# Shifted copies of the attention probabilities: VectorE copies in place of DMAs

## The diff under test

Three VectorE copies per portion take the place of three DMAs per block. The first portion follows the copy of the third transposed group and needs the first two; the second follows the add of x of tile 3 (tile 4 in the last block) and needs all four. The copy for dx = 1 reads partitions 0 to 31 of `T` one row lower, where partitions 16 to 31 hold the same high part, and writes them to partitions 0 to 31 of `Tlow`. The copy for dx = 2 goes from partitions 32 to 47 to the same ones. The copy for dx = 0 goes from partitions 32 to 47 to 0 to 15, over what the first wrote there; it waits for that one. ScalarE issues no DMA any more.

```diff
--- before.py
+++ after.py
@@ -56,7 +56,6 @@
 FIRST_LOGITS = (0, 0, 0)
 SECOND_LOGITS = (4, 4, 5)
 TURN = ((1, 5), (1, 5), (1, 6))
-SHIFT_AFTER = (3, 3, 4)
 WT_SCALE = 256.0
 PLAIN_TOP = 16.0
 PACKED = 3
@@ -151,7 +150,7 @@
         t1_done, max_done, sub_done = sem("t1_done"), sem("max_done"), sem("sub_done")
         exp_done, soft_step, probs_ready = sem("exp_done"), sem("soft_step"), sem("probs_ready")
         t2_done, t2_copied = sem("t2_done"), sem("t2_copied")
-        low_in = [sem(f"low_in{k}") for k in range(2)]
+        shift_step, low_ready = sem("shift_step"), sem("low_ready")
         sq_done = sem("sq_done")
         tot_done, group_done, group_copied = sem("tot_done"), sem("group_done"), sem("group_copied")
         norm_done = sem("norm_done")
@@ -244,7 +243,7 @@
             sp.wait_ge(vec_setup, VEC_L2)
             for u in range(UNITS):
                 if u == 2:
-                    sp.wait_ge(low_in[0], 48)
+                    sp.wait_ge(low_ready, 2)
                 if u >= 4 and u % 2 == 0:
                     sp.wait_ge(x_in[BLOCKS + (u - 4) // 4][u // 2 % 2], 32)
                 load(1, 1, u)
@@ -473,7 +472,7 @@
                 before = not (isinstance(at, int) and at == 0)
                 k1, n1 = (k, n - 1) if n else ((k - 1) % RING, COUNT[(k - 1) % BLOCKS] - 1)
                 if n == 0:
-                    until(pe, low_in[k % 2], 48 * (RING // 2 * i + k // 2 + 1))
+                    until(pe, low_ready, 2 * (RING * i + k + 1))
                 low_taps(k, n, 0)
                 if before:
                     until(pe, gelu_done, at)
@@ -568,15 +567,6 @@
                 act.wait_ge(sub_done, 2 * m + 2)
                 nc.scalar.activation(E[:, :, :], E[:, :, :], ACT.Exp).then_inc(exp_done, 1)
 
-            def shift_probs(t, kb, buf):
-
-
-                act.wait_ge(t2_copied, T2G * (t + 1))
-                flat = T[2 * NP:3 * NP, buf, :, :].rearrange("p y x -> p (y x)")
-                n = (WINDOWS[kb] - 1) * TW
-                for dx in range(3):
-                    act.dma_start(Tlow[dx * NP:(dx + 1) * NP, buf, 0:n], flat[:, dx:n + dx]).then_inc(low_in[buf], 16)
-
             def square(k, n, at):
 
                 act.wait_ge(y_done, at + 1)
@@ -616,7 +606,6 @@
 
             exponent(0)
             take_pos(2)
-            shift_probs(0, 0, 0)
 
             def body(i):
                 for k in range(RING):
@@ -629,8 +618,6 @@
                         act.wait_ge(conv_done, PASS * i + BEFORE[k] + n + 1)
                         gelu(k, n).then_inc(gelu_done, 1)
                         squares(i, k, SQUARES[kb][n])
-                        if n == SHIFT_AFTER[kb] and fronted(t + 1):
-                            shift_probs(t + 1, (k + 1) % BLOCKS, (k + 1) % 2)
 
             passes(act, body)
             for n in (-2, -1):
@@ -817,6 +804,25 @@
                 nc.vector.tensor_copy(T[:, k % 2, first:first + rows, 2:2 + W],
                                       tr16[:, 0:rows * W].rearrange("p (y x) -> p y x", x=W)).then_inc(t2_copied, 1)
 
+            def shift_probs(t, k, part):
+
+                kb, buf = k % BLOCKS, k % 2
+                split = sum(GROUPS[kb][:2])
+                dve.wait_ge(t2_copied, T2G * t + 2 * part + 2)
+                low = Tlow[:, buf, :]
+
+                def shifted(dx, first, end, top, src, row):
+                    n = (end - first) * TW - 2
+                    at = (first + row) * TW + dx
+                    window = T[src:src + top, buf, :, :].rearrange("p y x -> p (y x)")[:, at:at + n]
+                    return nc.vector.tensor_copy(low[dx // 2 * 2 * NP:dx // 2 * 2 * NP + top, first * TW:first * TW + n], window)
+
+                first, end = (0, split - 1) if part == 0 else (split - 1, WINDOWS[kb] - 1)
+                shifted(1, first, end, 2 * NP, 0, 1).then_inc(shift_step, 1)
+                shifted(2, first, end, NP, 2 * NP, 0)
+                dve.wait_ge(shift_step, 2 * t + part + 1)
+                shifted(0, first, end, NP, 2 * NP, 0).then_inc(low_ready, 1)
+
             def add_x(k, n, at):
 
                 dve.wait_ge(out_done, at + 1)
@@ -871,6 +877,8 @@
 
             for g in range(T2G):
                 copy_probs(0, 0, g, 0)
+            for part in range(2):
+                shift_probs(0, 0, part)
 
             def body(i):
                 for k in range(RING):
@@ -892,6 +900,11 @@
 
                         if fronted(t + 1):
                             copy_probs(t + 1, (k + 1) % RING, g, PASS * i + BEFORE[k])
+
+                    def shift_ahead(part):
+
+                        if fronted(t + 1):
+                            shift_probs(t + 1, (k + 1) % RING, part)
 
                     def finish_tile(n):
 
@@ -924,9 +937,11 @@
                     if kb == 2:
                         finish_tile(3)
                     copy_ahead(2)
+                    shift_ahead(0)
                     copy_ahead(3)
                     front(add_l0, m, mb, 1)
                     finish_tile(3 + (kb == 2))
+                    shift_ahead(1)
                     front(subtract_max, m, 1)
 
             passes(dve, body)
```

## The program it belongs to

```python
xp  = x + pos                                  # x: 16 x 256 x 96 x 96, f32
q   = xp . q_w + q_b
attn = softmax(q . k^T * 256 ** -0.5)          # over 16 prototypes
out = attn . v, then . out_w + out_b           # back to 256 channels
dw  = depthwise 3x3 convolution of out, padding SAME
out = out + gelu(batch_norm(dw))
y   = out + x
return group_norm(y)                           # 8 groups
```

## Where the time went without the edit

| what | value |
|---|---|
| median of three runs | 1229.62 us (1226.11 to 1239.71) |
| the profiled execution: its time, its span | 1237.07 us, 1235.2 us |
| TensorE matmuls busy | 983.6 us (80%) |
| VectorE busy | 743.3 us (60%) |
| ScalarE busy | 809.6 us (66%) |
| GpSimd busy | 348.8 us (28%) |
| mean granted TensorE clock | 0.92 of full speed |

### One profiled run, no edit

The page is one execution under the profiler, slowest core; times in us unless marked ns, Lnnn a source line. Parts: engine busy times, 40 slices in busy tenths (PEclk is TensorE's granted clock), DMA queues, the critical chain, the costliest instruction groups (busy, mean ns, idle before and its releaser), DMA issues.

```text
span 1235.2 us, 19586 instructions
## 1 busy us (share of the span) xinstructions
PE 983.6 (80%) x7200; PEld 378.7 (31%) x7200; DVE 743.3 (60%) x1515; ACT 809.6 (66%) x1152; POOL 348.8 (28%) x323
## 2 busy tenths in 40 slices
PE   5689798787968878797797878879787988878770
PEld 5433233222323322232232223323232322323220
DVE  2567667565756656575575657657565765656650
ACT  0058767586866767586585858668576866767770
POOL 2000512406051240604205060330506042060706
PEclk9889999898999989899898989989898998889995
DMA  9480487987878699687878879787897878789737
GB/s 341 159 309 12 147 291 255 284 291 248 293 266 284 250 301 295 227 299 234 299 250 297 291 241 293 242 303 263 293 304 240 292 248 300 251 292 303 266 110 306
DMA packets 62199, 323.36 MB, mean 262 GB/s; under 512 B 9120, under 2 KB 10400, under 8 KB 61856
## 3 DMA queue, kind: packets, MB, share of 16 engines
q1 hardware_dynamic: 57504, 307.42, 71.8%
q10 hardware_dynamic: 4608, 14.75, 5.8%
HBM read 156.40 MB, written 150.99 MB: 249 GB/s over the span
## 4 chain that ended last, share of the span: by engine, by line
issue 72%; POOL 24%; POOLq 3%
POOL ring L317 24%; POOLq L305 3%; POOL Tlow L284 0%; POOLq L73 0%; POOL ring L281 0%; POOL bnw L295 0%; POOLq L321 0%; POOL ring L279 0%; POOL bnw L292 0%; POOL bnw L297 0%; POOL T L288 0%; POOL ring L282 0%; POOL Z L285 0%; POOL T L289 0%; POOL A L280 0%
## 5 line engine op out<-in xcount | busy, mean ns | idle before, releaser
L615 ACT ACTIVATE acc_ps<-acc_ps,gb,gs 128x1024 f32<-128x1024 f32 (+1 forms) x288 | 335.4, 1165 | 329.3 <-PE acc_ps L460 211.9
L452 PE MATMUL acc_ps<-T,Wt 128*128 128x512 f16 (+1 forms) x1728 | 478.2, 406 | 1.2 <-DVE T L817 0.7
L834 DVE SCALAR_TENSOR_TENSOR ring<-acc_ps,ring 128x1024 f32<-128x1024 f32 (+1 forms) x288 | 347.1, 1205 | 61.4 <-PE acc_ps L467 59.5
L317 POOL TENSOR_SCALAR ring<-ring,aff 128x1536 f32<-128x1536 f32 x192 | 309.2, 1630 | 3.6 <-issue 3.6
L593 ACT ACTIVATE junk<-ring 128x1024 bf16<-128x1024 f32 (+1 forms) x288 | 298.5, 1037 | 0.9 <-DVE ring L834 0.9
L408 PE MATMUL lg_ps<-ring,A 128*32 128x384 f32 x1536 | 175.7, 583 | 114.6 <-DMA ring<-in_x 109.8
L307 POOL TENSOR_TENSOR aff<-gst 128x2 f32<-128x2 f32 x16 | 3.1, 195 | 861.1 <-DVE gst L848 861.1
L452 PEld LDWEIGHTS acc_ps<-T,Wt 128*128 128x128 f16 x1728 | 143.9, 98 | 291.3 <-issue 149.2
L460 PE MATMUL acc_ps<-Tlow,Wt 64*128 64x512 f16 x576 | 194.2, 406 | 28.1 <-DMA Tlow<-T 28.1
L467 PE MATMUL acc_ps<-T,Wt 64*128 64x512 f16 x576 | 183.1, 398 | 24.2 <-ACT acc_ps L615 23.6
L756 DVE TENSOR_TENSOR Ls<-lg_ps,L 128x384 f32<-128x384 f32 x96 | 53.6, 558 | 236.4 <-PE lg_ps L408 236.3
(11 more groups left out here) (106 smaller groups left out, 477.8 us busy)
## 6 DMA issues: line engine op xcount, KB each, us to landing
ring<-in_x SPq DMA_DIRECT2D x192, 768.0 KB, 6.2
out<-ring SPq DMA_DIRECT2D x192, 768.0 KB, 8.8
Tlow<-T ACTq DMA_DIRECT2D x48, 103.1 KB, 7.0
Tlow<-T ACTq DMA_DIRECT2D x48, 100.0 KB, 6.6
Tlow<-T ACTq DMA_DIRECT2D x48, 96.9 KB, 6.5
ring<-in_pos SPq DMA_DIRECT2D x1, 4096.0 KB, 15.4
ring<-in_kwT SPq DMA_DIRECT2D x1, 256.0 KB, 2.8
ring<-in_vwT SPq DMA_DIRECT2D x1, 256.0 KB, 3.0
```

What stands on the lines that cost most here:

```text
L317: nc.gpsimd.tensor_scalar(at_u, at_u, aff[:, 2, h:h + 1], aff[:, 4, h:h + 1], ALU.mult, ALU.add).then_inc(norm_done, 1)
L452: nc.tensor.matmul(acc, Wt[:, h * PASSES + dx, :], T[:, k % 2, 1 + y0:1 + y0 + rows, 1 + x0 + dx:1 + x0 + dx + cols], start=dx == 0 and no ...
L615: return nc.scalar.activation(flat, flat, ACT.Gelu, bias=gb[:, h:h + 1], scale=gs[:, h:h + 1])
L834: nc.vector.scalar_tensor_tensor(out=v, in0=acc.rearrange("p a (y x) -> p (a y) x", x=COLS)[:, 0:TILE_ROWS[k % BLOCKS], :], scalar=1.0, in ...
```

## Expected

TensorE, busy 80% of the span, sets the pace, with the store-and-reload loop nearly as long. 52 us off, 5 to 10 us back for VectorE, some 5 us for x: about 1190 us, range 1160 to 1232.

## On the chip

Faster: a run takes 2.7% less time than it did.

The changed kernel took 1197.56 us (median of 4 runs, 1196.53 to 1202.56) beside 1230.89 us for the kernel before in the same comparison: a ratio of 0.9729, 95% interval [0.9667, 0.9791], 33 us less. The forecast was 1190 us, with 1160 to 1232 as its range. The profiled run after took 1202.56 us. In the comparison of the last two experiments, three of the thirteen executions of the kernel before were in a slower state of the chip, so its time there is the median of the other ten, 1230.1 us.

The account below looks back on a forecast made before the run.

Parts of the forecast that it names:

- 52 us taken off for waits: TensorE's waits for shifted copies (28.1 us) and a ScalarE gelu (23.6 us) go: up to 52 us off its path.
- the 72 us of DMA engine time: The copies' queue took 5.8% of the 16 DMA engines' time, 4.5 us per image; removing it shortens the store-and-reload loop.
- small x term: TensorE's waits for reloaded x, 109.8 us in total, take back some 5 us of the gain.
- The price of the copies: Six VectorE copies per block, at most 260 us in all, mostly in idle gaps; 5 to 10 us back on the time.
- The other side: Odd-start copies and the others run near 1 ns per element, 10 us per block: 1270 us; chance of over 1% slower 0.13.

Follow-up runs that it names:

- the last two experiments: Kernel after with ScalarE's three DMAs per block issued again, no VectorE copies, no wait for shifted data: 1234.26 us at full size, 1188.23 us with 32 bytes per partition.

## Looking back

### Why the prediction was right in the time and wrong in the cause

**The time.** 1190 us was forecast and 1197.56 us measured, inside the range of 1160 to 1232 us; faster by over 1% had a chance of 0.73, and the ratio is 0.9729. The kernel got there by another way than the one that was priced, and that the number came out near was in part luck: 52 us taken off for waits that were worth nearly nothing stood where 46 us for the DMAs' bytes belonged.

**The main cause.** The gain is the DMA engines' time. The three DMAs per block moved 14.75 MB inside SBUF on the same 16 DMA engines as the 307 MB of loads and stores of x, and took 5.8% of their time. With nothing else changed, a kernel that issues these DMAs, waits for none of them and makes no VectorE copies took 1234.26 us with their full size and 1188.23 us with 32 bytes per partition: 46.0 us for the bytes (42 us if the smaller time is set beside the kernel before, 1230.1 us). Its mean step in the loop that stores two units of an image and reloads x in their place went from 11.35 to 10.93 us, as the change itself took it from 11.38 to 10.99 us. Six steps in each of 16 images make that some 40 us. An image's x arrives earlier by that, and the wait for x is TensorE's longest (109.8 us before). In the traces of these two runs the time went in three parts of like size: 14.0 us of waits for x, 13.3 us of waits for ScalarE and 12.1 us of matmul time at the lower granted clock (0.919 beside 0.935). How much of the last two follows from the loop is not shown. The Trainium skill, "DMA: Bandwidth & Descriptors", section "Issuing engines are not separate DMA queues", says that DMAs of all issuers run on the same 16 engines and interleave; these runs agree: the bytes of DMAs that ScalarE issues lengthened the steps of loads and stores that SyncE issues, and cost 46.0 us.

**The step that failed.** The sum took 52 us off for two TensorE waits, 28.1 us for the shifted data and 23.6 us for a gelu that ScalarE's issues made late, with the words "up to 52 us lies on TensorE's path". Neither was worth what was taken off. Without the wait for the data, and with the DMAs and issues of the kernel before kept, the kernel took 1234.26 us beside 1230.1 us, and the interval of the ratio, 0.998 to 1.0071, leaves that wait 2.5 us at most. With the issues kept and the bytes and copies away it took 1188.23 us, and with no issues and no copies 1188.62 us, though the first waits 15.2 us for gelus and the second 5.1 us; the issues were not taken away with the bytes left in, so that their price beside the bytes is not shown. A TensorE that is not held up there comes to the x wait earlier and waits longer: x arrives on a loop of its own, from the end of an image through six steps of store and reload, 65.3 of the 72.5 us from image to image. The prediction named that loop and that x would take some back, but gave it 5 us.

**The term that was left out.** The prediction saw the 72 us of DMA engine time and used it only as the reason for a small x term. Its worth is 46.0 us, 64% of the 72 us. The likely reason for that share is that the bytes cost only where they meet the loop's stores and reloads, and that loop fills 65 of an image's 72.5 us; no run varies it.

**The price of the copies.** Forecast were at most 0.9 us each and 260 us of VectorE's time, more likely 3 to 4 us for the six of a block, and 5 to 10 us of it on the path. They took 230.7 us in 288 copies, and leaving them all out saved 8.9 us. This term held. Its make-up did not: a copy takes 0.57 us where GpSimd is not normalising, 3.4 us for six, but up to 1.9 us while it is, and leaving out the third of them that falls there gave 6.8 of the 8.9 us. With them in place VectorE makes TensorE wait some 30 us more, while the wait for x is 102.2 us in place of 120.1 us.

**The other side.** The strongest way to a slower kernel was that copies from an odd element run near 1 ns per element. They do not: the copy with dx = 1, which starts at an odd element, took 0.560 us for 1598 elements on 32 partitions, and the even ones 0.568 us for as many on 16, both in the run that leaves out the copies beside GpSimd's normalisation.

**The sum that the runs give.** From 1230.1 us, 4.2 us on for the kernel without the wait for the data (within its noise), 46.0 us off for the bytes, 0.4 us on for the issues away, 8.9 us on for the copies: 1197.6 us. As each term is the difference of two neighbouring runs, this must come out at the measured 1197.56 us and confirms nothing; it says how the 33 us are shared out.

**What stays open.** With the VectorE copies in place the issues do cost: the kernel after with ScalarE issuing 32-byte DMAs took 1211.38 us, 13.8 us more, and TensorE waited 49.7 us for gelus in place of 3.3 us. A delay of VectorE alone or of ScalarE alone is mostly absorbed by the wait for x, both together are not; this reading fits the x wait, which shrank from 102.2 to 31.8 us in that run, but no run isolates it. That the 6.8 us gained by leaving out the copies beside GpSimd are due to GpSimd, rather than to these copies' place in the image, was not tried either.

### What to carry to other kernels

Before adding up waits, look for the longest one and what feeds it. Where TensorE waits for data of a loop that runs nearly as long as its own work, look first for what shortens the loop: here taking 28 us of another wait away gained nothing, and taking bytes off the loop's DMA engines gained 46 us. Small copies inside SBUF by DMA are paid out of the same engines as the streams: 14.75 MB beside 307 MB cost 46 us of 1234 us here, and three VectorE copies per portion in its idle time 9 us.

### What was not expected of the hardware

VectorE's f16 copies and GpSimd's f32 normalisation slow each other. Three copies take 3.8 us beside it and 1.7 us otherwise, and twelve GpSimd units 21.35 us in place of 19.30 us; with those copies left out GpSimd is back at 309.0 us for all its units, from 340.0 us. The Trainium skill, "SBUF — State Buffer", section "Who interferes with whom", states that VectorE copies in a two-port mode and GpSimd take turns at one shared pair of ports, each blocking the other for a whole instruction. The trace agrees in kind: over an image the overlap costs VectorE some 4 us and GpSimd 2 us. It does not show the ports.

The small DMAs were dear for their bytes. By the share of the 16 engines' time, 14.75 MB in 5.8% of 1235.2 us is 206 GB/s, and 307.42 MB in 71.8% is 347 GB/s.
